# First attention group: queries and keys staged in two token halves, sixteen score rows moved ahead, the keys' constant rows written earlier

## What was changed

The first group's queries and keys come in two halves of 512 tokens, the first half as soon as the first two of the four chunks have been spilled. The 16 score chunks that need only the first half (4 for each head) stand among pieces 46 to 57, where the blocks of ones stood; the other 32 follow as before. The eight blocks of ones stand in the unpacking, one in each of the chunks 3 to 10. The waits for the staged tiles follow the new counts.

```diff
@@ program_steps
         elif 5 <= k < 10:
             steps.append(("split_attn", k - 5))
+        if 3 <= k < 11:
+            steps.append(("ones", k - 3))
         ffn_until(PIECES_UNPACK[k])
         steps += [("unpack", 2 * k + 1), ("unpack_rest", 2 * k)]
...
-    entries[-1] += [("stage", 0, 0), ("stage", 0, 1)]
+    entries[15].append(("stage_half", 0))
+    entries[-1] += [("stage_half", 1), ("stage", 0, 1)]
...
-    for n in range(8):
-        steps.append(("ones", n))
-        ffn_until(PIECES_QKV + (PIECES_STAGED - PIECES_QKV) * (n + 1) // 8)
-    entries = [[("scores", 0, 0, h, n)] for h in range(GH) for n in range(len(CHUNKS))]
+    first = [("scores", 0, 0, h, n) for n in range(4) for h in range(GH)]
+    for n, score in enumerate(first):
+        steps.append(score)
+        ffn_until(PIECES_QKV + (PIECES_STAGED - PIECES_QKV) * (n + 1) // len(first))
+    entries = [[("scores", 0, 0, h, n)] for h in range(GH) for n in range(4, len(CHUNKS))]
...
@@ block.sync
+                elif s[0] == "stage_half":
+                    tokens = slice(s[1] * 512, (s[1] + 1) * 512)
+                    sp.wait_ge(spilled, 2 * (s[1] + 1) * SPILL)
+                    for h in (0, 2):
+                        for which, dst in ((1, KS), (0, QS)):
+                            src = qk_dram[0, 0, which].rearrange("c (r h) t -> (c r) h t", h=8)
+                            sp.dma_start(dst[0:KS_ROWS, 0, h:h + 2, tokens],
+                                         src[:, h:h + 2, tokens]).then_inc(staged[0][h // 2], 16)
...
@@ block.tensor
-                        if h % 2 == 0 and s[4] == 0:
-                            wait(pe, staged[g % 2][h // 2], 32 * ((b * NG + g) // 2 + 1))
+                        if b == g == 0 and s[4] in (0, 4) and h % 2 == 0:
+                            pe.wait_ge(staged[0][h // 2], 32 * (s[4] // 4 + 1))
+                        elif (b or g) and h % 2 == 0 and s[4] == 0:
+                            pe.wait_ge(staged[g % 2][h // 2], 32 * ((b * NG + g) // 2 + 1 + (1 if g % 2 == 0 else 0)))
```

## What the kernel has to compute

```python
def reference(x, w_attn, b_attn, w_proj, b_proj, gate_W, gate_s, up_W, up_s, down_W, down_s):
    xn = _layernorm(x, axis=-1)
    x = x + attn(xn, w_attn, b_attn, w_proj, b_proj) + ffn(xn, ...)
    return x

def attn(encodings, w_attn, b_attn, w_proj, b_proj):
    q, k, v = jnp.split(encodings @ w_attn + b_attn, 3, axis=-1)      # then split in 16 heads of 16
    scores = jnp.einsum('bhqd,bhkd->bhqk', q, k) / jnp.sqrt(HEAD_DIM)
    scores = jnp.where(causal, scores, -1e9)
    return jnp.einsum('bhqk,bhkd->bhqd', softmax(scores), v) ... @ w_proj + b_proj

def ffn(x, ...):                                       # Wg, Wu: 2048 x 256, Wd: 256 x 2048, dequantized
    gate, up = x @ Wg.T, x @ Wu.T
    gelu = jnp.tanh(0.7978845608028654 * (gate + 0.044715 * gate ** 3)) * gate * 0.5 + gate * 0.5
    return (gelu * up) @ Wd.T
```

## Where the time went without the edit

| | before |
|---|---|
| time, median of 3 runs (lowest to highest) | 1266.19 us (1264.62 to 1266.78) |
| profiled execution: its own time, its span in the profile | 1264.0 us, 1262.2 us |
| busy: TensorE, VectorE, ScalarE, GpSimd | 1161.6, 863.8, 760.2, 504.5 us |
| ScalarE busy from 60 to 75 us and from 75 to 90 us (unpacking) | 8.25 of 15 us, 9.79 of 15 us |
| granted TensorE clock, mean | 0.984 |
| first issue of a staging DMA of KS, of the first group | 114.17 us |
| GpSimd's last part of the fourth query/key chunk | 109.28 us, 1.17 us long |

### One profiled run, no edit

One profiled execution on the slowest core, in us unless ns is written; L12 is line 12 of the kernel. 1 busy time (PEld: TensorE's weight loads), 2 busy tenths in 40 slices (PEclk: granted clock), 3 DMA queues, 4 the chain that ended last, 5 costly groups with the idle time before them and its releaser, 6 DMA issues.

```text
span 1262.2 us, 22903 instructions
## 1 busy us (share of the span) xinstructions
PE 1161.6 (92%) x8396; PEld 854.2 (68%) x8396; DVE 863.8 (68%) x2239; ACT 760.2 (60%) x1550; POOL 504.5 (40%) x469
## 2 busy tenths in 40 slices
PE   5777889989998999999998999999999999999997
PEld 4667666767776776767776776767756666666666
DVE  8864967586867767596766767578686667676623
ACT  3567356656675655666665655556666555566772
POOL 4434443424343343534434244543434244433343
PEclk9789999999999999999999999999999999999999
DMA  6106001323312133411412033312422033302001
GB/s 152 43 25 194 7 27 59 94 76 112 99 52 68 34 110 124 112 58 52 127 59 69 35 96 118 92 49 68 123 72 85 10 119 104 98 10 60 27 26 50
DMA packets 70319, 94.48 MB, mean 75 GB/s; under 512 B 9920, under 2 KB 56384, under 8 KB 70208
## 3 DMA queue, kind: packets, MB, share of 16 engines
q1 hardware_dynamic: 62544, 86.53, 23.0%
q10 hardware_dynamic: 7664, 6.49, 1.7%
HBM read 48.57 MB, written 44.04 MB: 73 GB/s over the span
## 4 chain that ended last, share of the span: by engine, by line
PE 66%; DVE 19%; DMA 6%; ACT 3%; issue 3%; POOL 2%; SPq 1%; POOLq 0%; ACTq 0%; DVEq 0%
PE bank L913 20%; PE bank L1076 10%; PE bank L1037 10%; PE bank L986 9%; PE bank L1022 8%; DVE MX L826 4%; DVE bank L828 4%; PE bank L968 3%; DMA QF<-in_L_attn_encodings 3%; PE bank L1009 2%; DMA QS<-qk_parts 2%; DVE A L879 2%; PE bank L978 2%; POOL A L610 1%; DVE A L873 1%
## 5 line engine op out<-in xcount | busy, mean ns | idle before, releaser
L680 ACT ACTIVATE PR<-bank 128x512 f32<-128x512 f32 (+3 forms) x768 | 369.9, 492 | 346.3 <-PE bank L1022 342.9
L610 POOL TENSOR_TENSOR A<-A,U 128x512 f32<-128x512 f32 x128 | 165.8, 1295 | 364.5 <-DVE A L879 364.5
L828 DVE CUSTOM_DVE_ANT_0 bank<-bank,causal 128x128 f32<-128x128 f32 (+3 forms) x512 | 248.6, 492 | 81.8 <-PE bank L986 79.4
L986 PE MATMUL bank<-KS,QS 96*128 96x512 bf16 (+3 forms) x768 | 238.9, 334 | 44.0 <-DVE MX L828 22.0
L1076 PE MATMUL bank<-WD,HI 128*128 128x256 f32 x1024 | 255.0, 315 | 19.1 <-POOL LO L615 18.7
L1022 PE MATMUL bank<-QS,KS 99*128 99x512 bf16 (+3 forms) x768 | 254.0, 337 | 5.3 <-DMA QS<-MT 3.9
L913 PE MATMUL bank<-xT,WG 128*128 128x256 f32 x1536 | 248.2, 300 | 5.3 <-DVE xT L787 5.3
L913 PE MATMUL bank<-xT,WU 128*128 128x256 f32 x1536 | 248.4, 300 | 0.0
L913 PEld LDWEIGHTS bank<-xT,WG 128*128 128x128 f32 x1536 | 209.4, 191 | 29.7 <-issue 19.7
L913 PEld LDWEIGHTS bank<-xT,WU 128*128 128x128 f32 x1536 | 208.0, 191 | 19.2 <-issue 9.5
L826 DVE TENSOR_REDUCE MX<-bank 128x1 f32<-128x512 f32 x256 | 175.6, 686 | 62.4 <-PE bank L986 61.1
(11 more groups left out here) (105 smaller groups left out, 1200.4 us busy)
## 6 DMA issues: line engine op xcount, KB each, us to landing
KS<-qk_parts SPq DMA_DIRECT2D x32, 384.0 KB, 6.0
QS<-qk_parts SPq DMA_DIRECT2D x32, 384.0 KB, 7.2
qk_parts<-PX SPq DMA_DIRECT2D x28, 384.0 KB, 2.6
head_outputs<-OD SPq DMA_DIRECT2D x32, 256.0 KB, 2.0
qk_parts<-PX SPq DMA_DIRECT2D x28, 256.0 KB, 3.0
xn_parts<-PX SPq DMA_DIRECT2D x12, 512.0 KB, 3.7
xT<-xn_parts ACTq DMA_DIRECT2D x12, 512.0 KB, 3.8
res<-in_L_attn_encodings SPq DMA_DIRECT2D x20, 256.0 KB, 3.0
```

Source lines behind the costliest of these rows:

```text
L610: nc.gpsimd.tensor_tensor(A[:, i % 2, :], A[:, i % 2, :], U[:], ALU.mult).then_inc(product, 1)
L680: nc.scalar.activation(PR[:, t % 2, h, 0:512 - off], wbank[use % 2][:, 0:512 - off], ACT.Exp, scale=0.25).then_inc(w_free, 1)
L828: nc.vector.tensor_tensor_reduce(out=bank[:, 0:w], in0=bank[:, 0:w], in1=causal[:, 512 - w:], scale=1.0, scalar=LOWEST, op0=ALU.add, op1=A ...
L986: last = nc.tensor.matmul(dst[:, 0:k1 - k0], QS[0:KS_ROWS, g % 2, h, qb * P:(qb + 1) * P], KS[0:KS_ROWS, g % 2, h, k0:k1], start=True, sto ...
```

## Timing with the edit

Faster: a run takes 0.88% less time than it did.

| | before | after |
|---|---|---|
| time, median of 4 runs each (lowest to highest) | 1266.49 us (1264.62 to 1268.7) | 1255.76 us (1254.95 to 1256.73) |
| ratio of the times, 95% interval | | 0.9912 (0.9894 to 0.9931) |
| profiled execution: its own time, its span | 1264.0, 1262.2 us | 1256.05, 1254.3 us |
| busy: TensorE, VectorE, ScalarE, GpSimd | 1161.6, 863.8, 760.2, 504.5 us | 1162.2, 865.2, 759.7, 504.5 us |
| issue of the DMA that carries group 0's maxima into QS ("the mark") | 160.99 us | 151.22 us |

The kernel became faster, by 10.7 us in the medians. No engine's work changed; it was arranged differently. In the kernel after, the lines have moved: L828 and L826 (the maxima) are L842 and L840, L642 (the ones) is L656, L986 (the score products) is L1002.

A forecast was written before the change was run, and what follows sets the result against it. The prediction took VectorE's maxima to bound the score stretch, ScalarE and the staging the stretch ahead; -8 - 1 + 2.5 = -6.5 us gave 1259.7 us, range 1255.5 to 1265.5.

The forecast's parts named there:

- the price of the ones in the unpacking: Unpacking: of the 8.4 us of ScalarE for eight blocks of ones, an estimated third, +2.5 us, reaches the path.
- The two gains: Start of the kernel: 8 us off the score stretch and 1 us off the stretch ahead of it.
- all three terms: Start of the kernel: -8 us in the score stretch, -1 us ahead of it, +2.5 us in the unpacking.
- Sixteen maxima at 0.492 us: Score stretch: moving 16 masked maxima out takes 7.9 us of VectorE, so 8 us, off the path.
- VectorE goes on binding them: Score stretch: the 32 maxima that stay cost 18.8 us, plus feed-forward work in between, and VectorE still sets their pace.
- The early stretch: Ahead of the remaining maxima: same 12 pieces, first half staged by about 112 us, end near 125 us, gain 1 us.
- What follows should only start earlier: Rest of the kernel after the score stretch: TensorE keeps it full, so it only starts earlier; no size of its own.
- The strongest way to the other side: Kernel start: ones delay unpacking in full, +8.4 us, late first half lengthens the stretch before the maxima 3 us: 1269.6 us.

## Afterwards

### Why the prediction had the mechanism right and its sum too small

The kernel went from 1266.49 to 1255.76 us, 10.7 us or 0.9912 of the time (0.9894 to 0.9931); forecast were 6.5 us and 1259.7 us. The main cause is the one that was forecast: sixteen row maxima of the first group left a stretch that was nearly full of VectorE's work (29.20 of 32.21 us) and went, thanks to the earlier half of the staging, to one in which VectorE had stood idle (busy 3.90 of 15 us from 110 to 125 us). The stretch they left became 8.94 us shorter. With this alone, the ones left where they were, the kernel took 1258.27 us beside 1266.28 us (0.9926, 0.9900 to 0.9953); with the ones moved alone it took 1264.16 us (0.9975, 0.9955 to 0.9995).

The step that failed is the size of the terms, first of all the price of the ones in the unpacking: 2.5 us were put down, and the pair of profiles shows 1.1. The two gains were put about 0.9 us too small each (8 where 8.9 was measured, 1 where 1.95 was), so all three terms err to the same side. One by one:

- Sixteen maxima at 0.492 us take 7.9, about 8 us, from the stretch of the maxima. Right, and a little small: from the first maximum there to the end of the last it went from 32.21 to 23.27 us, 8.94 us. VectorE's busy time fell by 7.52 us. The other 1.42 us was idle time of VectorE, which the sum left out: its waits for score products fell from 2.7 to 1.1 us. About 0.4 us of it goes with TensorE's clock, since with the ones alone moved the clock stayed at 1.00 and the stretch took 31.81 us. That the rest is the handover of two PSUM banks between TensorE and VectorE, which each row needs beside its maximum, is argued and not shown.
- "VectorE goes on binding them" was too strong. In the kernel before with those sixteen maxima done twice where they stood, the stretch grew by 3.95 us and not by 7.9: VectorE had 3.01 us idle in it, and back to back sixteen such operations occupy 6.4 us where their durations add up to 7.8. In the changed kernel TensorE is busy 9.55 of 10 us in it, as much as VectorE with 9.29.
- The early stretch, ahead of the maxima that stayed, ends 1 us sooner, with ScalarE at about 6, VectorE at 12 and TensorE at 12 to 13 us, and the first half staged by about 112 us. The loads were right: 6.63, 12.06 and 12.54 us in the 13.84 us from the first moved product on, and TensorE took that product at 111.5 us without waiting for the staging. The size was off: from the first query/key product to the first maximum not moved it took 34.69 us instead of 36.64, 1.95 us less. The ones did that: with them left in that stretch it took 36.63 us.
- A third of the ones' 8.4 us, 2.5 us, reaches the path of the unpacking. This term, an estimate from ScalarE's busy share of 55 to 65%, was mis-sized most. The first query/key product began 1.1 us later in the pair of profiles. In three kernels without ones in the unpacking it began at 88.52 to 90.09 us, in four with them at 89.24 to 91.06 us, 1.0 us later in the mean with a scatter larger than that. With the ones written twice it began at 91.82 us, so a further 8.4 us of ScalarE cost 1.2 us there beside the changed kernel. The stretch behind it became 1.56 us longer, where TensorE ran the first products at a granted clock of 0.50, its level of 1.2 GHz (2.91 instead of 1.64 us). The third would have fitted that second set, not the first.
- Measured to the issue of the DMA that sends the first group's maxima, the three terms are -8.93 - 1.95 + 1.11 = -9.77 us. The medians differ by 10.7 us, and the interval of their ratio stands for 8.7 to 13.4 us, so it holds 9.77 and not 6.5.
- What follows should only start earlier. Nearly: from one group to the next the lead of the changed kernel moved between 6.1 and 10.0 us, and at the end of the two profiled executions 7.9 us were left. TensorE's waits for later stagings were longer (14.2 us beside 11.4 us from 350 us on); what sets them was not tried.
- The strongest way to the other side, each block of ones in full and an early stretch 3 us longer, did not occur. Its second half needs the first half of the staging to land late, and with the rows and the ones moved but the group staged whole, as before, that was seen: TensorE waited 9.78 us, the early stretch became 10.7 us longer, and the kernel took 1269.2 us beside 1266.28 us, slower than before (1.0021, 1.0006 to 1.0035).

### What to carry to other kernels

Where one engine paces a stretch and stands idle in the one ahead of it, look for the share of its work whose inputs are there earlier, and stage that share by itself: moving the order without the earlier input made this kernel slower. Take the gain from the difference of the two stretches, with the engine's idle time and the other engines' share of the moved work in it, and not from the operations' durations alone. Setup work belongs where its engine waits for others. Writing it twice shows what more of it would cost there, which in this kernel was more than the first set did (2.7 us beside 1.1).

### What the runs showed of the hardware

VectorE's operations back to back take less time than their durations. In the kernel with the maxima twice where they were, row maxima of 128, 256, 384 and 512 columns have durations of 0.28, 0.42, 0.55 and 0.69 us, and the operation behind each starts 0.20, 0.33, 0.47 and 0.61 us after it:

```profile
126.73 0.28 DVE L827 TENSOR_REDUCE OP<-bank 128x1 f32<-128x128 f32 x1
126.93 0.29 DVE L831 CUSTOM_DVE_ANT_0 bank<-bank,causal 128x128 f32<-128x128 f32 x1
127.14 0.14 DVE L831 DVE_READ_ACCUMULATOR2_ANT MX<- 128x1 f32 x1
127.14 0.42 DVE L827 TENSOR_REDUCE OP<-bank 128x1 f32<-128x256 f32 x1
127.47 0.42 DVE L831 CUSTOM_DVE_ANT_0 bank<-bank,causal 128x256 f32<-128x256 f32 x1
127.81 0.14 DVE L831 DVE_READ_ACCUMULATOR2_ANT MX<- 128x1 f32 x1
127.81 0.55 DVE L827 TENSOR_REDUCE OP<-bank 128x1 f32<-128x384 f32 x1
128.28 0.55 DVE L831 CUSTOM_DVE_ANT_0 bank<-bank,causal 128x384 f32<-128x384 f32 x1
...
129.06 0.69 DVE L827 TENSOR_REDUCE OP<-bank 128x1 f32<-128x512 f32 x1 [0.17 <-PE bank L989]
129.67 0.69 DVE L831 CUSTOM_DVE_ANT_0 bank<-bank,causal 128x512 f32<-128x512 f32 x1
```

By these starts one set of the sixteen maxima takes 4 x (0.20 + 0.33 + 0.47 + 0.61) = 6.4 us of VectorE, not 7.8. The Trainium skill has a figure for this on its page "Vector Engine (DVE) Microarchitecture Reference", section "5.2 Measured stream behaviour on trn2": 1.0417 ns per column and about 75 ns per instruction where instructions follow each other; an estimate by it gives 0.21, 0.34, 0.48 and 0.61 us for the four widths, and the trace agrees within 0.01 us, though the page measured 32-bit integers at 1024 columns and more, and these are f32 values at 128 to 512.

A wait of TensorE can cost more than itself. After 9.78 us without work, in the kernel whose first group was staged whole, its clock was granted at 0.50, the level of 1.2 GHz, for the next 7.8 us. After 4.39 us, in the kernel before, it was 0.50 from 127.5 to 130 us. In the changed kernel it stayed at 1.00 from 110 to 150 us.
